# A recurrence step with all three gates from moving weights, in 64-column halves stacked in a column group's rows

## Chip, cores and metric

One Trainium2 chip, 8 cores, one program on all of them. Two cores share each of the four sequences. The metric is the device time of the slowest core, in microseconds.

## What is computed

```
def cell(h, x):
    gi = x @ W_ih + b_ih
    gh = h @ W_hh + b_hh
    r = sigmoid(i_r + h_r); z = sigmoid(i_z + h_z)
    n = tanh(i_n + r * h_n)
    return (1 - z) * n + z * h
h = scan(cell, cond, x)                  # 512 steps, D = 512
x = x + attention(h)                     # latent attention, 16 heads, causal
x = x + ffn(cond2(x, queries=cond))      # mixing, layer norm, ternary weights
```

Each core runs the whole recurrence of its sequence, 512 steps that depend on one another, and the attention of finished tiles between the steps. Weights and state are split into a high and a low fp16 part, so that a product of two float32 numbers is a sum of fp16 products.

## The kernel before

The state h lies with its 512 values as 128 rows by C = 4 columns. A step of the recurrence has these parts.

**TensorE** (`gate_inputs` L407 to L417, `step` on L419 to L447). For r and z the weights move and the state stands: the gates' 1024 columns are cut into 4 column groups of 256, each with its own 32 rows of `rz_bank`, and the stationary operand has two columns (a zero or first part, and the state part). L415 adds the input of the step by a one-hot column, four matmuls. L425 multiplies the low half of the weights with the first part of the state (4 chunks by 4 groups, 16 matmuls), L432 the high half with both parts (16). L616 are warming matmuls in steps without other work. For n the weights stand (128 x 128) and the state moves: L440 and L443, 16 matmuls each, with 2 and 4 columns, into `n_bank`, which already has the layout of the state, 128 rows.

**VectorE** (`step`, L953 to L985). L963 transposes r's 128 columns of `rz_bank` in blocks of 32, L964 and L966 z's two halves; L957 adds two rows of a gate (once for r, once for z). L971 is a scan over `n_bank` that computes bias + r times sum for all columns; L977 and L979 are scans of the new state, one into fp16 and one into float32, L982 makes its second fp16 part, L983 and L985 scale it for the next step and for the history.

**ScalarE** (`step` L760 to L771). tanh of r (L762), of z (L764), of n (L766), then `put_n` L775: the input of n for the next step, into `n_bank`.

The engines' queues are written out by hand. Each engine runs, for t = 0 to 511, its `step(t)` and its `between(t)` (TensorE: `between`, `gate_inputs`, `step`), and `between` holds all that is not recurrence, by tables of steps: input products of later tiles (`gi_rz` L367 from step 5, 56 steps; `gi_n`, 12 steps), folding of attention weights (16 heads of 3 steps each, FOLD_PACE), sums of absolute weights, and the attention units (`PHASES`: rotation L1038, exponent L819, normalisation L1052 and L1054, output halves L831). VectorE's low part of an input gate (L951) waits for ScalarE's high part (L758) of the same `between`. GpSimd makes the ternary weights meanwhile. After the loop come the last tile's attention, the mixing and the feed-forward part.

Waits around the change: `rz_mm` (transposes wait for L432), `r_and_s` (the n scan waits for L443 and for r's tanh, 2 a step), `h_done` (L425 waits for L977), `h_low` (L432 waits for L982), `turned` (the inputs of the next step wait for the transposes), `n_put`.

## Time and profile before

| | |
|---|---|
| median of three runs | 1711.0 us |
| all three | 1714.6, 1711.0, 1705.4 us |
| the profiled execution: time and span | 1705.4 us, span 1705.4 us (slowest core) |
| other cores of it | from 1694.3 us |
| TensorE busy, VectorE, ScalarE, GpSimd | 95%, 68%, 31%, 18% |

The profiled execution is the run of 1705.4 us; nothing lies around its span. Times in the tables below are microseconds from the span's start, ns where it says mean. "PE" is TensorE's matmul, "DVE" VectorE, "ACT" ScalarE. A TensorE row that holds several matmuls covers them from the first start to the last end; the ends are modelled.

### The profile page before, as it was taken

What the parts mean: (1) busy time and instruction counts of PE and PEld (TensorE: products, weight loads), DVE (VectorE), ACT (ScalarE), POOL (GpSimd) and SP (SyncE); (2) the same over time, 40 slices, a digit from 0 to 9 for tenths busy, and PEclk for the clock granted to TensorE, in tenths of its full rate; (3) what the DMA queues carried; (4) which work ended last, traced back from release to release, by engine and by line L of the source; (5) the groups of instructions that cost most, each with busy time, mean ns of one, the idle gap of its engine ahead of it and who ended that gap; (6) DMA issues with size and microseconds to landing.
All of it is one profiled execution on the core that took longest, in us unless ns stands there. A gap on an engine that the chain in (4) does not pass through costs nothing. (4 is left out here: it accounts for less than half of the span.)

```text
span 1705.4 us, 92153 instructions; the slowest of 8 cores (1694.3 to 1705.4 us)
## 1 busy us (share of the span) xinstructions
PE 1617.8 (95%) x40485; PEld 1205.4 (71%) x40485; DVE 1160.2 (68%) x6391; ACT 529.1 (31%) x2659; POOL 301.5 (18%) x303
## 2 busy tenths in 40 slices
PE   5999999999889999999998999999999999999998
PEld 2666687777656786667766778777877787777777
DVE  3666667776787677677677776777677766666443
ACT  3233344442222332123222332233223332333223
POOL 0000001000799305860066000000000000000000
PEclk9999999999988899689989999999999999999999
DMA  9011114430222101210011000000000000000400
GB/s 276 24 34 47 47 47 125 136 118 4 74 86 67 32 4 31 67 58 4 4 41 46 4 4 4 4 4 4 4 4 4 4 4 4 4 3 4 150 1 14
DMA packets 21095, 68.05 MB, mean 40 GB/s; under 512 B 5074, under 2 KB 7890, under 8 KB 20180
## 3 DMA queue, kind: packets, MB, share of 16 engines
q0 software_dynamic: 9984, 31.47, 6.0%
q1 hardware_dynamic: 10708, 30.68, 5.7%
q8 instruction: 317, 5.19, 1.3%
q14 instruction: 86, 0.70, 0.1%
HBM read 55.32 MB, written 6.82 MB: 36 GB/s over the span
## 5 line engine op out<-in xcount | busy, mean ns | idle before, releaser
L440 PEld LDWEIGHTS bank<-h_parts,late 128*128 128x128 f16 x8192 | 434.1, 96 | 121.3 <-issue 121.3
L440 PE MATMUL bank<-h_parts,late 128*128 128x2 f16 x8192 | 479.3, 165 | 0.0
L443 PE MATMUL bank<-h_parts,late 128*128 128x4 f16 x8192 | 472.6, 165 | 0.0
L443 PEld LDWEIGHTS bank<-h_parts,late 128*128 128x128 f16 x8192 | 439.5, 96 | 0.0
L762 ACT ACTIVATE n_coef<-pre 128x4 f32<-128x4 f32 x512 | 106.9, 209 | 985.0 <-DVE pre L957 985.0
L425 PE MATMUL bank<-late,h_parts 128*2 128x256 f16 x8192 | 329.2, 280 | 36.7 <-DVE h_parts L977 28.6
L963 DVE STREAM_TRANSPOSE turn<-bank 128x128 f32<-128x128 f32 x512 | 162.1, 317 | 265.5 <-PE bank L432 261.2
L432 PE MATMUL bank<-late,h_parts 128*2 128x256 f16 x8192 | 330.6, 282 | 8.3 <-DVE h_parts L982 8.0
L425 PEld LDWEIGHTS bank<-late,h_parts 128*2 128x2 f16 x8192 | 169.2, 83 | 111.1 <-DVE h_parts L977 84.6
L432 PEld LDWEIGHTS bank<-late,h_parts 128*2 128x2 f16 x8192 | 196.9, 86 | 56.7 <-DVE h_parts L982 20.1
L977 DVE TENSOR_TENSOR_SCAN h_parts<-h_coef,h_arg 128x32 f16<-128x32 f32 x512 | 125.0, 244 | 142.0 <-ACT h_arg L766 142.0
L957 DVE TENSOR_TENSOR pre<-turn 128x4 f32<-128x4 f32 x1024 | 184.8, 180 | 19.5
L1233 POOL TENSOR_TENSOR rms<-rms,minus_half 64x2 f32<-64x2 f32 (+1 forms) x7 | 4.9, 704 | 922.9 <-DVE rms L1004 922.9
L415 PE MATMUL bank<-late,onehot 128*2 128x256 f16 x2048 | 145.6, 274 | 13.2 <-DVE turn L966 10.8
L415 PEld LDWEIGHTS bank<-late,onehot 128*2 128x2 f16 x2048 | 45.6, 79 | 131.3 <-issue 92.2
L764 ACT ACTIVATE h_coef<-pre 128x4 f32<-128x4 f32 x512 | 107.0, 209 | 82.6 <-DVE pre L957 43.8
L966 DVE STREAM_TRANSPOSE turn<-bank 128x64 f32<-128x64 f32 x512 | 124.2, 243 | 0.0
L982 DVE TENSOR_TENSOR h_parts<-h_full,h_parts 128x4 f16<-128x4 f32 x512 | 112.0, 219 | 17.6
L1208 POOL DMA_DIRECT2D raw<-in_ffn x96 | 51.9, 540 | 348.7 <-ACT below L780 345.8
L979 DVE TENSOR_TENSOR_SCAN h_full<-h_coef,h_arg 128x32 f32<-128x32 f32 x512 | 108.0, 211 | 0.1
L766 ACT ACTIVATE h_arg<-n_sum 128x8 f32<-128x8 f32 x512 | 107.6, 210 | 0.2
L964 DVE STREAM_TRANSPOSE turn<-bank 128x64 f32<-128x64 f32 x512 | 105.9, 207 | 0.0
(186 smaller groups left out, 2182.8 us busy)
## 6 DMA issues: line engine op xcount, KB each, us to landing
raw<-in_ffn POOLq DMA_DIRECT2D x96, 256.0 KB, 3.1
fold_in<-in_fold SPq DMA_DIRECT2D x16, 576.0 KB, 4.5
tern_scratch<-tern_piece POOLq DMA_DIRECT2D x48, 128.0 KB, 2.1
late<-tern_scratch SPq DMA_DIRECT2D x3, 2048.0 KB, 15.7
wqk_mem<-in_w_hh SPq DMA_DIRECT2D x4, 768.0 KB, 11.8
wvo_mem<-in_w_ih SPq DMA_DIRECT2D x4, 768.0 KB, 15.9
w_rope_in<-in_w_rope SPq DMA_DIRECT2D x8, 192.0 KB, 5.0
x_t<-in_x_t SPq DMA_DIRECT2D x1, 1024.0 KB, 14.2
```

Source lines behind the costliest of these rows:

```text
L415: pe.matmul(rz_bank[32 * j:32 * j + 2, 0:2 * P], onehot[:, t % HALF_P, :], rz_in[:, t // HALF_P, j * 2 * P:j * 2 * P + 2 * P], start=True, ...
L425: pe.matmul(rz_bank[32 * j:32 * j + 2, 0:2 * P], h_parts[:, c, 6:8], w_low[:, c, j * 2 * P:j * 2 * P + 2 * P], start=False, stop=False, sk ...
L432: mm = pe.matmul(rz_bank[32 * j:32 * j + 2, 0:2 * P], h_parts[:, c, 4:6], w_high[:, c, j * 2 * P:j * 2 * P + 2 * P], start=False, stop=(c ...
L440: pe.matmul(n_terms[:, m, 1:5:2], w_low[:, c, RZ + m * P:RZ + m * P + P], h_parts[:, c, 6:7].to_broadcast([P, 2]), start=(m == 0 and c == ...
L443: mm = pe.matmul(n_terms[:, m, 1:5].rearrange("p (i s) -> p i s", i=2), w_high[:, c, RZ + m * P:RZ + m * P + P], h_parts[:, c, 4:6].unsque ...
L766: act.activation(h_arg[:, :, 1:4:2], n_sum[:, :, 5].unsqueeze(2).to_broadcast([P, C, 2]), ACT.Tanh, scale=0.5 / UP).then_inc(n_gate, 1)
L957: dve.tensor_tensor(pre[:, i], turn[:, i, :, 0], turn[:, i, :, 1], ALU.add).then_inc(signal, 1)
L963: dve.transpose(flat(turn[:, 0]), rz_bank[:, 0:P]).then_inc(turned, 1)
L966: dve.transpose(flat(turn[:, 1, C // 2:]), rz_bank[:, P + HALF_P:2 * P]).then_inc(turned, 1)
L977: dve.tensor_tensor_scan(flat(h_parts[:]), flat(h_coef[:]), flat(h_arg[:]), 0.0, ALU.mult, ALU.add).then_inc(h_done, 1)
L979: dve.tensor_tensor_scan(flat(h_full[:]), flat(h_coef[:]), flat(h_arg[:]), 0.0, ALU.mult, ALU.add).then_inc(h_done, 1)
L982: dve.tensor_tensor(h_parts[:, :, 4], h_full[:, :, 4], h_parts[:, :, 5], ALU.subtract).then_inc(h_low, 1)
```

## The change

All three gates' sums are made in one way, with the state standing and the weights moving. The 512 columns of a gate are cut into 4 column groups of 128, and a group's 128 columns into two halves of 64 (`sub`). Both halves go to the same 64 columns of the bank, in different rows of the group: the stationary operand of the second half has its columns shifted by two (four for n), with zeros ahead. So r takes 64 columns of `rz_bank`, z the next 64, and n 64 columns of `n_bank`.

- A step on TensorE has 16 + 16 small matmuls of inputs and n's bias, by one-hots (L415 was 4), 64 low, 64 high, and 32 + 32 for n, each with 64 columns; before 4, 16, 16 and 32. Warming matmuls are 3 for 4.
- VectorE transposes 64 columns for r, 64 for z, and, new, 64 for n, for which it waits for `n_mm`. L957's sums take rows of both halves. The scan of n reads the turned copy, 16 cells in place of 24; the scans of h have 20 in place of 32. L982 becomes one of 8 cells.
- ScalarE gets `copy_high` (the first part of h, again, for the high products; TensorE waits for `h_copied` beside `h_low`), and L983 and L985, which leave VectorE. `put_n` goes.
- Input products: n's gate is made as r's and z's, 84 steps from step 3 (7 tiles by 12) in place of 56 and 12; the weights' folding takes 2 steps a head for 3, with both `fold_vo` halves in one step.
- Set-up: the low half of the weights is made by one operation of VectorE (before by a subtraction there and a copy on ScalarE); the biases of all gates are spread by matmuls; five small loads in place of seven.

```diff
--- before.py
+++ after.py
+W_UP = 1024.0
...
-WARM = 4
+WARM = 3
...
+    gate_in = late[:, 2 * half_cols:].bitcast(F16).rearrange("p (t n) -> p t n", t=2 * NT)
+    n_coef = sb("n_coef", [P, C, 4])
+    n_sum = sb("n_sum", [P, C, 4])
+    turn = sb("turn", [P, 2, 2, 32])
+    turn_n = sb("turn_n", [P, 2 * 32])
     pre = sb("pre", [P, 2, C])
-    h_arg = sb("h_arg", [P, C, 8])
-    h_coef = sb("h_coef", [P, C, 8])
-    h_parts = sb("h_parts", [P, C, 8], F16)
-    h_full = sb("h_full", [P, C, 8])
+    h_arg = sb("h_arg", [P, C, STATE])
+    h_coef = sb("h_coef", [P, C, STATE])
+    h_parts = sb("h_parts", [P, C, CHUNK_CELLS], F16)
+    h_full = sb("h_full", [P, C, STATE])
     hist = sb("hist", [P, C, T])
 
-    bias_rows = flat(hist[:])[0:1, 0:2 * RZ].rearrange("p (i n) -> p i n", i=2)
+    h_out = flat(h_parts[:])[:, 0::STATE_CELL]
+    h_first = h_parts[:, :, 4 * STATE_CELL]
+    h_pairs = sb("h_pairs", [P, C, PAIR], F16)
+    h_rest, h_again = h_pairs[:, :, 4:PAIR:2], h_pairs[:, :, 5:PAIR:2]
+    bias_rows = [flat(hist[:])[0:1, 0:GATE_D], wvo_mem[0:1, GATES * C * D:GATES * C * D + GATE_D]]
 
...
-    RZ_STEP = [None] + [5 + 8 * (i - 1) for i in range(1, 2 * NT)]
-    N_STEP = [None] + [RZ_STEP[-1] + 8 + C * (i - 1) for i in range(1, NT)]
-    FOLD_STEP = N_STEP[-1] + C
-    FOLD_PACE = 3
+    GI_STEP = [None] + [3 + GATES * C * (i - 1) for i in range(1, 2 * NT)]
+    FOLD_STEP = GI_STEP[-1] + GATES * C + 1
+    FOLD_PACE = 2
...
+    r_turned, z_turned = (turn[:, i].rearrange("p k s -> p (k s)") for i in range(2))
+    n_put = turn_n[:].rearrange("p (y k s) -> p k y s", y=4, k=2)
+    n_terms = turn_n[:, 0:4 * C]
+    N_CONST = 5
...
-            sp.wait_ge(r_and_s, 2 * T)
-            sp.wait_ge(n_put, T)
+            sp.wait_ge(n_mm, T)
...
-                    pe.wait_ge(gi_rz_done, 2 * (t // HALF_P) + 2)
-                for j in range(4):
-                    pe.matmul(rz_bank[32 * j:32 * j + 2, 0:2 * P], onehot[:, t % HALF_P, :],
-                              rz_in[:, t // HALF_P, j * 2 * P:j * 2 * P + 2 * P], start=True, stop=False,
-                              skip_group_check=True)
+                    pe.wait_ge(gi_done, GATES * (t // HALF_P) + GATES)
+                tile, hot = t // HALF_P, onehot[:, t % HALF_P]
+                for gate in range(2):
+                    for sub in range(2):
+                        for j in range(4):
+                            pe.matmul(rz_bank[32 * j:32 * j + 4, gate * SUB:gate * SUB + SUB],
+                                      hot[:, HOT - 2 * sub:HOT - 2 * sub + 4],
+                                      gate_in[:, tile, cols(gate, j, sub)], start=(gate == 0 and sub == 0), stop=False,
+                                      skip_group_check=True)
+                for sub in range(2):
+                    for j in range(4):
+                        pe.matmul(n_bank[32 * j:32 * j + 8, 0:SUB], hot[:, HOT - 4 * sub:HOT - 4 * sub + 8],
+                                  hn_bias[:, cols(0, j, sub)], start=(sub == 0), stop=False, skip_group_check=True)
+                for sub in range(2):
+                    for j in range(4):
+                        pe.matmul(n_bank[32 * j:32 * j + 8, 0:SUB], hot[:, HOT - 2 - 4 * sub:HOT - 2 - 4 * sub + 8],
+                                  gate_in[:, tile, cols(2, j, sub)], start=False, stop=False, skip_group_check=True)
+
+            def cols(gate, j, sub):
+
+                first = gate * D + j * P + sub * SUB
+                return slice(first, first + SUB)
+
+            def gate_sums(gate, w, parts, cell, last=False):
+
+
+                for c in range(C):
+                    for sub in range(2):
+                        state = parts[:, c, cell - 1 - 2 * sub:cell + 1]
+                        for j in range(4):
+                            mm = pe.matmul(rz_bank[32 * j:32 * j + 2 + 2 * sub, gate * SUB:gate * SUB + SUB], state,
+                                           w[:, c, cols(gate, j, sub)], start=False, stop=(last and c == C - 1),
+                                           skip_group_check=True)
+                return mm
+
+            def new_sums(w, last=False):
+
+                for c in range(C):
+                    for sub in range(2):
+                        for j in range(4):
+                            mm = pe.matmul(n_bank[32 * j:32 * j + 4 + 4 * sub, 0:SUB], h_pairs[:, c, 4 - 4 * sub:],
+                                           w[:, c, cols(2, j, sub)], start=False, stop=(last and c == C - 1),
+                                           skip_group_check=True)
+                return mm
 
             def step(t):
 
 
                 pe.wait_ge(h_done, max(2 * t, 1))
-                for c in range(C):
-                    for j in range(4):
-                        pe.matmul(rz_bank[32 * j:32 * j + 2, 0:2 * P], h_parts[:, c, 6:8],
-                                  w_low[:, c, j * 2 * P:j * 2 * P + 2 * P], start=False, stop=False,
-                                  skip_group_check=True)
+                for gate in range(2):
+                    gate_sums(gate, w_low, h_parts, 4 * STATE_CELL)
 
                 pe.wait_ge(h_low, t + 1)
-                for c in range(C):
-                    for j in range(4):
-                        mm = pe.matmul(rz_bank[32 * j:32 * j + 2, 0:2 * P], h_parts[:, c, 4:6],
-                                       w_high[:, c, j * 2 * P:j * 2 * P + 2 * P], start=False, stop=(c == C - 1),
-                                       skip_group_check=True)
+                pe.wait_ge(h_copied, t + 1)
+                for gate in range(2):
+                    mm = gate_sums(gate, w_high, h_pairs, 5, last=True)
                 mm.then_inc(rz_mm, 1)
 
-                pe.wait_ge(n_put, t + 1)
-                for m in range(C):
-                    for c in range(C):
-                        pe.matmul(n_terms[:, m, 1:5:2], w_low[:, c, RZ + m * P:RZ + m * P + P],
-                                  h_parts[:, c, 6:7].to_broadcast([P, 2]), start=(m == 0 and c == 0), stop=False,
-                                  skip_group_check=True)
-                        mm = pe.matmul(n_terms[:, m, 1:5].rearrange("p (i s) -> p i s", i=2),
-                                       w_high[:, c, RZ + m * P:RZ + m * P + P],
-                                       h_parts[:, c, 4:6].unsqueeze(1).to_broadcast([P, 2, 2]), start=False,
-                                       stop=(m == C - 1 and c == C - 1), skip_group_check=True)
-                mm.then_inc(r_and_s, 1)
+                new_sums(w_low)
+                new_sums(w_high, last=True).then_inc(n_mm, 1)
 
...
                         fold_qk(head)
                     else:
-                        fold_vo(head, k - 1)
+                        fold_vo(head, 0)
+                        fold_vo(head, 1)
...
                 if t not in busy:
-                    stay_warm(rz_bank[0:1, 2 * P:4 * P], rz_in[:, 0, 0:2 * P], WARM)
+                    stay_warm(rz_bank[0:1, 2 * P:4 * P], gate_in[:, 0, 0:2 * P], WARM)
...
+            def copy_high(t):
+
+                if t > 0:
+
+                    act.wait_ge(n_mm, t)
+                act.activation(h_again, h_first.unsqueeze(2).to_broadcast([P, C, 2]), ACT.Copy).then_inc(h_copied, 1)
 
             def step(t):
                 act.wait_ge(r_pre, t + 1)
-                act.activation(n_coef[:, :, 3], pre[:, 0], ACT.Tanh, scale=0.5 / UP).then_inc(r_and_s, 1)
+                act.activation(n_coef[:, :, 2], pre[:, 0], ACT.Tanh, scale=0.5 / SUM_UP).then_inc(r_gate, 1)
                 act.wait_ge(z_pre, t + 1)
-                act.activation(h_coef[:, :, 2], pre[:, 1], ACT.Tanh, scale=-0.5 / UP).then_inc(z_gate, 1)
+                act.activation(h_coef[:, :, 2], pre[:, 1], ACT.Tanh, scale=-0.5 / SUM_UP).then_inc(z_gate, 1)
                 act.wait_ge(n_pre, t + 1)
-                act.activation(h_arg[:, :, 1:4:2], n_sum[:, :, 5].unsqueeze(2).to_broadcast([P, C, 2]), ACT.Tanh,
-                               scale=0.5 / UP).then_inc(n_gate, 1)
-                if (t + 1) % P == 0 and t + 1 < T:
-                    act.wait_ge(gi_n_done, ((t + 1) // P) * C + C)
-                if t + 1 < T:
-                    put_n(t + 1)
-
-            def put_n(t):
-
-                act.activation(n_terms[:, :, 5], n_in[:, t], ACT.Copy).then_inc(n_put, 1)
+                act.activation(h_arg[:, :, 1:4:2], n_sum[:, :, 3].unsqueeze(2).to_broadcast([P, C, 2]), ACT.Tanh,
+                               scale=0.5 / SUM_UP).then_inc(n_gate, 1)
+
+                act.wait_ge(h_done, 2 * t + 2)
+                copy_high(t + 1)
+                act.wait_ge(h_done, 2 * t + 3)
+                act.activation(h_arg[:, :, 0:3:2], h_full[:, :, 4].unsqueeze(2).to_broadcast([P, C, 2]), ACT.Copy,
+                               scale=1.0 / UP).then_inc(h_put, 1)
+                act.activation(hist[:, :, t], h_full[:, :, 4], ACT.Copy, scale=1.0 / UP).then_inc(h_kept, 1)
 
...
             def step(t):
                 def gate(i, signal):
 
-                    dve.wait_ge(turned, 3 * t + 1 + 2 * i)
-                    dve.tensor_tensor(pre[:, i], turn[:, i, :, 0], turn[:, i, :, 1], ALU.add).then_inc(signal, 1)
+                    dve.wait_ge(turned, 3 * t + 1 + i)
+                    rows = turn[:, i, :, 0:4].rearrange("p k (a s) -> p k a s", a=2)
+                    dve.tensor_tensor(pre[:, i].rearrange("p (k a) -> p k a", k=2), rows[:, :, :, 0], rows[:, :, :, 1],
+                                      ALU.add).then_inc(signal, 1)
 
 
 
                 dve.wait_ge(rz_mm, t + 1)
-                dve.wait_ge(h_put, t + 1)
-                dve.transpose(flat(turn[:, 0]), rz_bank[:, 0:P]).then_inc(turned, 1)
-                dve.transpose(flat(turn[:, 1, 0:C // 2]), rz_bank[:, P:P + HALF_P]).then_inc(turned, 1)
+                dve.transpose(r_turned, rz_bank[:, 0:SUB]).then_inc(turned, 1)
+                dve.transpose(z_turned, rz_bank[:, SUB:2 * SUB]).then_inc(turned, 1)
                 gate(0, r_pre)
-                dve.transpose(flat(turn[:, 1, C // 2:]), rz_bank[:, P + HALF_P:2 * P]).then_inc(turned, 1)
                 gate(1, z_pre)
-
-
-                dve.wait_ge(r_and_s, 2 * t + 2)
-                dve.tensor_tensor_scan(flat(n_sum[:]), flat(n_coef[:]), n_bank[:, 0:6 * C], 0.0, ALU.mult, ALU.add
+                dve.wait_ge(n_mm, t + 1)
+                dve.transpose(n_put, n_bank[:, 0:SUB]).then_inc(turned, 1)
+
+
+                dve.wait_ge(turned, 3 * t + 3)
+                dve.wait_ge(r_gate, t + 1)
+                dve.tensor_tensor_scan(flat(n_sum[:]), flat(n_coef[:]), n_terms, 0.0, ALU.mult, ALU.add
                                        ).then_inc(n_pre, 1)
 
 
                 dve.wait_ge(n_gate, t + 1)
                 dve.wait_ge(z_gate, t + 1)
-                dve.tensor_tensor_scan(flat(h_parts[:]), flat(h_coef[:]), flat(h_arg[:]), 0.0, ALU.mult, ALU.add
+                dve.wait_ge(h_put, t + 1)
+                dve.tensor_tensor_scan(h_out, flat(h_coef[:]), flat(h_arg[:]), 0.0, ALU.mult, ALU.add
                                        ).then_inc(h_done, 1)
                 dve.tensor_tensor_scan(flat(h_full[:]), flat(h_coef[:]), flat(h_arg[:]), 0.0, ALU.mult, ALU.add
                                        ).then_inc(h_done, 1)
                 dve.wait_ge(h_done, 2 * t + 3)
-                dve.tensor_tensor(h_parts[:, :, 4], h_full[:, :, 4], h_parts[:, :, 5], ALU.subtract).then_inc(h_low, 1)
-                dve.tensor_scalar(h_arg[:, :, 0:3:2], h_full[:, :, 4].unsqueeze(2).to_broadcast([P, C, 2]), 1.0 / UP, None,
-                                  ALU.mult).then_inc(h_put, 1)
-                dve.tensor_scalar(hist[:, :, t], h_full[:, :, 4], 1.0 / UP, None, ALU.mult).then_inc(h_kept, 1)
+                dve.tensor_tensor(h_rest, h_full[:, :, 4].unsqueeze(2).to_broadcast([P, C, 2]),
+                                  h_first.unsqueeze(2).to_broadcast([P, C, 2]), ALU.subtract).then_inc(h_low, 1)
 
...
         rows = w.shape[0]
-        r, z, n = (w[:, g * D:(g + 1) * D] for g in range(3))
+        return w.reshape(rows, GATES, 4, 2, 2, 32).transpose(0, 1, 2, 4, 3, 5).reshape(rows, GATE_D)
```

## Rows read from the trace of the kernel before

**Rows 1.** The page's head, its busy line, and the two queues that bring instructions.

```profile
span 1705.4 us, 92153 instructions; the slowest of 8 cores (1694.3 to 1705.4 us)
...
PE 1617.8 (95%) x40485; PEld 1205.4 (71%) x40485; DVE 1160.2 (68%) x6391; ACT 529.1 (31%) x2659; POOL 301.5 (18%) x303
...
q8 instruction: 317, 5.19, 1.3%
q14 instruction: 86, 0.70, 0.1%
...
```

**Rows 2.** Three stretches, L963 alone (stretch, length, busy us (x starts), granted clock, DMA).

```profile
...
38.70:390.00 351.30, 38.28 (x121) 1.00 0.24 74
390.00:926.00 536.00, 50.53 (x160) 0.90 0.14 41
...
926.00:1582.10 656.10, 73.05 (x231) 1.00 0.02 4
...
```

**Rows 3.** Timeline of VectorE over one plain step (start, us, engine, line, operation).

```profile
...
811.94 0.32 DVE L963 STREAM_TRANSPOSE turn<-bank 128x128 f32<-128x128 f32 x1 [0.69 <-PE bank L432]
812.18 0.21 DVE L964 STREAM_TRANSPOSE turn<-bank 128x64 f32<-128x64 f32 x1
...
812.38 0.24 DVE L966 STREAM_TRANSPOSE turn<-bank 128x64 f32<-128x64 f32 x1
812.65 0.17 DVE L957 TENSOR_TENSOR pre<-turn 128x4 f32<-128x4 f32 x1
812.82 0.20 DVE L971 TENSOR_TENSOR_SCAN n_sum<-n_coef,bank 128x24 f32<-128x24 f32 x1
813.30 0.23 DVE L977 TENSOR_TENSOR_SCAN h_parts<-h_coef,h_arg 128x32 f16<-128x32 f32 x1 [0.28 <-ACT h_arg L766]
...
813.67 0.18 DVE L982 TENSOR_TENSOR h_parts<-h_full,h_parts 128x4 f16<-128x4 f32 x1
...
813.83 0.17 DVE L985 TENSOR_SCALAR hist<-h_full 128x4 f32<-128x4 f32 x1
814.68 0.32 DVE L963 STREAM_TRANSPOSE turn<-bank 128x128 f32<-128x128 f32 x1 [0.68 <-PE bank L432]
...
```

**Rows 4.** Timeline of TensorE over the same step.

```profile
...
811.82 0.18 PE L440 MATMUL bank<-h_parts,late 128*128 128x2 f16 x1
...
812.62 0.17 PE L443 MATMUL bank<-h_parts,late 128*128 128x4 f16 x1
...
813.17 0.28 PE L415 MATMUL bank<-late,onehot 128*2 128x256 f16 x4
813.58 0.61 PE L425 MATMUL bank<-late,h_parts 128*2 128x256 f16 x16
814.01 0.61 PE L432 MATMUL bank<-late,h_parts 128*2 128x256 f16 x16
...
```

**Rows 5.** Groups by line: one of the four-matmul groups of the gate inputs (count | busy, mean ns).

```profile
...
L415 PE MATMUL bank<-late,onehot 128*2 128x256 f16 x2048 | 145.6, 274 | 13.2 <-DVE turn L966 10.8 <-DVE late L951 2.0
...
```

**Rows 6.** Timeline of ScalarE and VectorE around an exponent step and a rotation.

```profile
...
802.11 0.26 ACT L831 ACTIVATE rz_bias<-bank 128x128 f16<-128x128 f32 x1
...
802.94 0.15 DVE L1052 RECIPROCAL row_inv<-row_sum 128x1 f32<-128x1 f32 x1
...
803.51 0.32 DVE L963 STREAM_TRANSPOSE turn<-bank 128x128 f32<-128x128 f32 x1
...
805.47 0.92 DVE L1038 TENSOR_TENSOR q_rot<-bank,rope_q 64x64 f32<-64x64 f32 x4
...
```

**Rows 7.** Timeline of TensorE, one input product of the early steps.

```profile
...
135.74 1.08 PE L367 MATMUL bank<-wvo_mem,x_t 128*64 128x512 f32 x4
...
```

**Rows 8.** Groups by line: the low and the high part of an input gate.

```profile
...
L951 DVE TENSOR_TENSOR late<-lat_sq,late 64x512 f16<-64x512 f32 x15 | 10.3, 690 | 0.5
...
L758 ACT ACTIVATE late<-lat_sq 128x512 f16<-128x512 f32 x15 | 9.2, 614 | 3.0 <-DVE lat_sq L945 3.0
...
```

**Rows 9.** Timeline of VectorE in a step beside GpSimd's work.

```profile
...
742.37 1.11 DVE L982 TENSOR_TENSOR h_parts<-h_full,h_parts 128x4 f16<-128x4 f32 x1
...
```

More of the change, by code:

```diff
@@ L33 @@
 PRODUCTS = ((0, 0), (0, 1), (1, 0))
-LOW = 4096.0
-RZ = 2 * D
+W_UP = 1024.0
+SUM_UP = UP * W_UP
+GATES = 3
+GATE_D = GATES * D
+SUB = P // 2
+HOT = 6
+HOT_CELLS = HOT + 8
+STATE = 5
+STATE_CELL = 4
+CHUNK_CELLS = STATE * STATE_CELL
+PAIR = 8
 TW = 512
@@ L317, in _ @@
             load_wih(0)
-            for i, name in enumerate(("rz_bias", "rz_bias2")):
-                sp.dma_start(bias_rows[:, i], a[name]).then_inc(ld_const, 16)
-            for dst, src in ((ident, "ident"), (onehot, "onehot"), (n_bias, "n_bias"), (h0, "h0"), (hn_bias, "hn_bias")):
+            for row, name in zip(bias_rows, ("bias_in", "bias_state")):
+                sp.dma_start(row, a[name]).then_inc(ld_const, 16)
+            for dst, src in ((ident, "ident"), (onehot, "onehot"), (h0, "h0")):
                 sp.dma_start(dst[:], a[src]).then_inc(ld_const, 16)
@@ L395, in fold_vo @@
             def fold_vo(head, half):
-                if half == 0 and head == 0:
-                    pe.wait_ge(gi_n_done, C * NT)
-                elif half == 0:
+                if half == 0 and head > 0:
                     pe.wait_ge(vo_out, head)
@@ L662, in between @@
                         project_rope(g)
-            busy = set(range(RZ_STEP[1], FOLD_STEP + FOLD_PACE * NH))
+            busy = set(range(GI_STEP[1], FOLD_STEP + FOLD_PACE * NH))
             for at, parts in parts_at.items():
@@ L677, in _ @@
                 pe.wait_ge(ld_wih[c], 16)
-                for s in range(2):
-                    gi_rz(0, s, c)
-                for m, out in enumerate((rope_bank, s_bank, turn_bank, o_bank)):
-                    mm = pe.matmul(out[:, 0:P], w_ih[:, c, RZ + m * P:RZ + m * P + P], x_t[:, c, 0:P], start=(c == 0),
-                                   stop=(c == C - 1))
-                    if c == C - 1:
-                        mm.then_inc(gi_n_mm, 1)
-                if c == 0:
-                    pe.wait_ge(bias_added, 1)
-                    for s in range(2):
-                        mm = pe.matmul((rz_bank, n_bank)[s][:], ones[0:1, :], bias_rows[:, 0, s * 512:s * 512 + 512],
-                                       start=True, stop=True)
-                    mm.then_inc(bias_mm, 1)
+                for s in range(GATES):
+                    gi(0, s, c)
+                if c == 0:
+                    pe.wait_ge(bias_added, 2)
+                    for s, out in enumerate((rz_bank, n_bank, rope_bank)):
+                        pe.matmul(out[:], ones[0:1, :], bias_rows[0][:, s * D:s * D + D], start=True, stop=True)
+                    pe.matmul(o_bank[:], ones[0:1, :], bias_rows[1][:, 2 * D:], start=True, stop=True
+                              ).then_inc(bias_mm, 1)
             pe.wait_ge(bias_spread, 1)
+            pe.wait_ge(hn_split, 1)
             pe.wait_ge(ld_x[1], 16)
             pe.wait_ge(w_split[0], C)
-            pe.wait_ge(w_split[2], C)
+            pe.wait_ge(w_split[1], C)
             for t in range(T):
@@ L1080, in between @@
                 for tile in range(1, 2 * NT):
-                    for s in range(2):
-                        if t == RZ_STEP[tile] + C * s + C - 1:
-                            gi_rz(tile, s)
-                        elif t == RZ_STEP[tile] + C * s + C:
+                    for s in range(GATES):
+                        if t == GI_STEP[tile] + C * s + C - 1:
+                            gi(tile, s)
+                        elif t == GI_STEP[tile] + C * s + C:
                             gi_low_part(tile, s)
@@ L1166, in _ @@
             dve.wait_ge(bias_mm, 1)
[L1167 to L1169 removed]
+            for s, spread in enumerate((rz_bank, n_bank, rope_bank)):
+                copied = dve.tensor_copy(in_bias[:, s * D:s * D + D], spread[:])
+            copied.then_inc(bias_spread, 1)
+            dve.wait_ge(hn_high, 1)
+            dve.scalar_tensor_tensor(hn_bias[HALF_P:, :], o_bank[HALF_P:, :], UP, hn_bias[HALF_P:, :], ALU.mult, ALU.subtract
+                                     ).then_inc(hn_split, 1)
@@ L1170, in _ @@
             for c in range(2, C):
-                split_rest(c)
+                split_low(c)
             dve.wait_ge(bias_spread, 1)
-            for s in range(2):
-                gi_rz(0, s)
-            for s in range(2):
+            for s in range(GATES):
+                gi(0, s)
+            for s in range(GATES):
                 gi_low_part(0, s)
```

171 lines of the change are left out of this document (66 added, 105 removed).

## The prediction

> **What bounds the kernel now.** I read the head of the page first: of 1705.4 us, TensorE is busy 95%, VectorE 68%, ScalarE 31% [rows 1]. That share does not name the limit, since a step of the recurrence is one chain through three engines. So I counted steps: the first transpose of a step (L963) starts in 121 + 160 + 231 = 512 steps over 1543.4 us, 3.02 us each. They average 2.90 us up to 390 us, 3.35 between 390 and 926, 2.84 after that [rows 2]. In the middle the clock is granted at 0.90, elsewhere at 1.00. What lies outside the loop is 38.7 us before and 123.3 behind.
>
> Then I followed one plain step by the timeline [rows 3, 4]. From L963 at 811.94 the n scan starts 0.88 later, the state scan at 1.36, the low products at 813.58 (0.28 behind the state scan), the high products at 814.01 and the next L963 at 814.68: 2.74 us in all. The reader is to see two hand-overs. The high products do not wait for VectorE: they start when the low ones have streamed, 0.43 us for 16 matmuls. The n scan at 812.82 waits for nearly two things at once: VectorE's own row (the z sum starts at 812.65 and takes 0.17) and the 32 n matmuls, of which the first starts at 811.82, the last at 812.62, and one takes 0.17. After the state scan, VectorE has 0.53 us of own work to L985, and then 0.78 us free for other work.
>
> **The path of a changed step**, from the r transpose (Y = 0). The r transpose has 64 columns in place of 128: by L964 and L966 0.21 to 0.24 against 0.32 [rows 3]. The z transpose starts at 0.13 (about half of the 0.24 from L963 to L964). Sums wait for their transpose: 0.26 and about 0.41, by the 0.27 from L966 to its sum [rows 3]. The n transpose is new. It needs the n products; these follow the high ones with no change of array shape between them. Now that change costs about 0.12: L432 starts 0.67 ahead of L963, L440 0.12 ahead, 0.55 later, and the high products stream 0.43 of it [rows 3, 4].
>
> A group of four concurrent matmuls of 64 columns is priced at 29 ns: a quarter of the 0.43/4 = 108 ns of a group of 256 columns, plus 2 ns. The far bounds come from the same rows: 27 ns, a plain quarter, and 4 x 25 = 100 ns, from the 32 pairs of L440/L443, whose starts are 25 ns apart [rows 4]. I take the lower because L415 shows four matmuls in 0.28 us where one takes 0.27 [rows 4, 5]: between column groups the start costs a few ns. So low, high and n are 16 groups each, 0.46 us each; gate inputs and biases 8 groups, 0.23.
>
> From the last high group, result and hand-over take about 0.24 (0.19 for a short matmul, 0.05 to the transpose), so n is there at 0.46 + 0.24 - 0.24 = 0.46; the n transpose goes at 0.49 and the n scan 0.27 later at 0.76 (now 0.88). Scans of 16 and 20 cells in place of 24 and 32: 24 cells take 0.20, 32 cells 0.23 [rows 3], so I give 0.01 each. tanh follows at 0.99 and the state scan at 1.23 (now 0.48 from scan to scan), the low products at 1.49, high at 1.95, the last high group at 2.40, next Y at 2.64. The path gains **0.10 us** of 2.74: 0.12 before the n scan, 0.02 on scans, less 0.04, as low start to transpose takes 1.14 for 1.10.
>
> What hides the rest. The new copy on ScalarE (h_copied) starts behind the state scan at about 1.46 and ends at 1.65; the high products need it at 1.95: 0.3 spare. h_low, now 8 cells, ends at about 1.8, spare 0.15. The wait on both stands at the head of TensorE's high products, with only these, n and the next step's inputs behind it. The gate inputs wait for the n transpose (0.70), and with 0.23 plus three warming matmuls (0.32) end at 1.25, under 1.49; TensorE's other work of a step is hidden up to 1.0 us, as against 0.85 now.
>
> **Moved from VectorE to ScalarE** are the two scalings L983 and L985, 0.16 us of VectorE [rows 3]. VectorE is free from 1.70 in place of 1.96. That pays in steps where it is late now: L1038 takes 0.92 and ends 2.88 behind its step's L963 [rows 6], a step of 2.92; it becomes 2.66. But ScalarE's other work starts at 1.84 instead of 1.33, since it first waits for both state scans. In the step with the softmax exponent, ScalarE's L831 begins 1.40 ahead of the next L963, so 1.33 into the step; the exponent follows, VectorE's reciprocal at 802.94, and the normalisation ends just before 803.51 [rows 6]. Shifted by 0.5, that step becomes about 3.15. Per unit of six steps after 926 us: 4 x 0.09 + 0.25 + 0.1 - 0.4 = 0.3 gained, 0.06 a step.
>
> **By stage.** Up to 390 us: 84 steps with input products (before: 56 and 12). Their L367 takes 1.08 us [rows 7], of which 1.0 holds up what is behind, and now TensorE is the chain: 0.80 + 0.12 + 0.86 + 0.11 + 1.0 + 0.1 for changes of shape, 2.99; changed 0.46 x 3 + 0.23 + 1.0 + 0.1 = 2.7. In 21 of them VectorE's low part waits for ScalarE's high part (0.61 and 0.69, [rows 8]), which now starts 0.5 later: + 0.45. The 32 fold steps carry both halves and the same shift, with copies of up to 512 columns on ScalarE and the same on VectorE (so again up to 0.6 and 0.7): about 3.1 against 2.8 in 48. Sum 227 + 9 + 99 + 16 = 351 against 351.3: nothing gained. From 390 to 926, 160 steps at 0.08: 13 us; the steps beside GpSimd's work keep their stall (L982 takes 1.11 where it takes 0.18, [rows 3, 9]). After 926, 231 at 0.06: 14 us. Set-up: a third input gate adds 0.61 + 0.69 + 0.69 on two engines; ScalarE's four low copies of 1536 columns, three times L758's, go to VectorE, where they replace a subtraction: + 1, with ends from -3 to + 3. What is behind the loop stays. The loads lose two small ones (seven to five), under the weights' load; the last DMAs wait for the n products of the last step instead of two signals, at the same point. Sum - 27 + 1: **-26 us**, 1679 on the profiled execution. That one is 5.6 us under the median of the three runs, 1711.0, so I predict 1685.
>
> A step against this change: the Trainium skill, "TensorEngine Tiling (Array Packing)", Performance Considerations, says to take no tiling factor out of a dimension that is already small, as a matmul has about 60 cycles of overhead. By that rule 64 columns sit just above the overhead, and splitting them costs at most the 0.04 us above; read for every matmul, on its own, it is the first rival.
>
> **Rivals.**
> *TensorE cannot be fed* (slower). A step takes 224 pairs of load and matmul in place of 68 (and 3 warming ones for 4). The path decides from a group price of about 30.5 ns: 48 groups x 1.3 ns is the whole gain. The queues q8 and q14 brought 5.89 MB for 92153 instructions, 64 bytes each; q8's 317 packets used 1.3% of 16 engines' span, 1.12 us each for 16 KB [rows 1]. That is 256 instructions, 4.4 ns each if packets come one by one, 35 ns a group: + 0.28 us a step, + 117 net, 1828. At 25 ns a pair everywhere the n products take 1.6 us and low and high 3.2, a step is 1.6 + 0.27 + 0.47 + 0.26 + 3.2 + 0.24 = 6.0 us, and the kernel about 3230. For it: nothing in the trace runs denser than a pair in 25 ns for long. Against: L415's four matmuls starting within some 10 ns [rows 4, 5]. Chance 0.20, a quarter of that the hard form. The Trainium skill, "TensorE: Matmul & The Clock Gate", Part 1, gives about 25 ns as the least start-to-start time however few the columns; its Part 3 gives some 4 ns between concurrent tiles. The trace agrees with both in their own place, and has no long run of short tiles.
>
> *The clock falls* (slower). A plain step now streams 0.11 + 0.43 (warm) + 0.86 + 0.80 = 2.2 of 2.74, then 0.23 + 0.32 + 1.38 = 1.93 of 2.64. At the lower level, 1.2 GHz, 48 groups cost 24 ns more each: 1.15 us a step; a third of the 391 steps behind 390 us give + 150, 1835. For: 0.90 in the middle. Against: 1.00 in 926 to 1582 [rows 2]. Chance 0.08.
>
> *ScalarE eats the gain* (no change): if the exponent and fold steps lose 0.3 more, one in three steps, 0.05 to 0.06 a step, 1711. Chance 0.12. This is also the case that the change does not do what it says: transposes of half the width that save nothing, since L966 takes 0.24 for half of L963's 0.32.
>
> *It gives more*: if the 160 middle steps, where TensorE is slow, gain 0.3 each, by the shorter n phase (0.46 for 0.80 + 0.12) where TensorE is the chain, 0.22 x 160 = 35 us more: 1650. Chance 0.10.
>
> **How the numbers follow.** Forecast 0.50, with its own range 1665 to 1702. Faster by over 0.5% (under 1702.4, about what a measurement of this kernel can tell from no change) is 0.50 + 0.10; same 0.12; slower 0.20 + 0.08. The range goes from the larger gain, 1640, to the soft forms of both slower cases, 1835; the hard form and tails stay outside.
>
> **What would show it.** Plain steps of 2.64; 16 groups of four in 0.46 us, low and high; n scan 0.76 behind the r transpose; L1038's step at 2.66, the exponent's at 3.15; clock 1.00 after 926. A group above 31 ns, a gap of TensorE with "issue" in the middle of a phase, or a clock under 1.00 there would make it wrong.

## The result, and the profile after

The changed kernel takes 3698.4 us (median of 4 runs), the kernel before beside it 1712.8: ratio 2.164, 95% interval 2.155 to 2.172. I predicted 1685, with a range to 1835.

The head of the page of the changed kernel, its busy line, two rows of its 40 slices, and its instruction queue (before: [rows 1]):

```profile
span 3706.5 us, 252695 instructions; the slowest of 8 cores (3656.9 to 3706.5 us)
PE 2356.1 (64%) x120241; PEld 1882.5 (51%) x120241; DVE 1035.4 (28%) x5380; ACT 662.4 (18%) x3672; POOL 301.0 (8%) x303
PE   5666666665656666566666666666666666666679
PEclk7777777776667665666556566666666666667669
q8 instruction: 942, 15.43, 1.8%
```

TensorE is still the busiest engine, yet idle for a third of the span; nobody else is busy. q8, the queue that brings TensorE's instructions, has 942 packets where it had 317: 16.4 KB each, 256 instructions of 64 bytes (TensorE's 241256 loads, matmuls and waits on semaphores, divided by 256, are 942). The costliest groups of the same page (busy, mean ns of one, then idle before it and what ended most of that):

```profile
L454 PE MATMUL bank<-late,h_pairs 128*4 128x64 f16 (+1 forms) x32768 | 528.3, 223 | 566.5 <-issue 566.5
L444 PE MATMUL bank<-late,h_pairs 128*2 128x64 f16 (+1 forms) x32768 | 510.5, 221 | 388.0 <-issue 387.2
L444 PE MATMUL bank<-late,h_parts 128*2 128x64 f16 (+1 forms) x32768 | 562.5, 222 | 164.6 <-issue 159.1
L973 DVE STREAM_TRANSPOSE turn<-bank 128x64 f32<-128x64 f32 x512 | 127.9, 250 | 1623.5 <-PE bank L444 1623.4
```

VectorE waits 1623 us for TensorE in front of the r transpose (L973), and TensorE waits for nothing that another engine does: its idle time ends by "issue". The timeline of TensorE shows in what form:

```profile
2501.14 0.66 PE L444 MATMUL bank<-late,h_pairs 128*2 128x64 f16 x64
2501.62 0.41 PE L454 MATMUL bank<-late,h_pairs 128*4 128x64 f16 x27
2504.73 0.69 PE L454 MATMUL bank<-late,h_pairs 128*4 128x64 f16 x37 [2.70 <-issue]
```

Where instructions are there, 64 matmuls stream in 0.66 us, at the price I gave them: (0.66 - 0.22)/15 = 29 ns a group of four. The granted clock is 1.00 there; at 2508.60, where it is 0.50, the same 64 take 1.02 us, 53 ns a group. Then, in the middle of one line of n products, TensorE stands still for 2.70 us. I counted TensorE's instructions (loads, matmuls and waits on semaphores) from one hole to the next, a hole being over 1 us between two starts: of 653 counts 370 are exactly 256, 273 are 512 and 5 are 768. The 632 holes with the same line on both sides make 1317 us, from start to start. Nine in ten of them end 2.2 to 2.9 us after the start of q8's last packet. In the DMA view of 2500 to 2520 us q8 has 5 packets:

```profile
q8 instruction: 5, 0.08, 1.8%
```

That is one block per 4 us, with the DMA engines 1.8% busy for it. Over the loop (first to last r transpose, 3529.7 us) 930 packets start, one per 3.80 us; the closest two are 3.22 us apart.

Since nearly all holes lie a whole number of 256 instructions apart, the border between two blocks is known all through the program; call it a crossing. Around the rows above blocks begin at 2500.81, 2504.73 and 2508.47 us, and packets start at 2502.03 and 2505.78. So a packet starts about 1.2 us behind the first instruction of one block, and the first instruction of the next block comes 2.7 us behind the packet. Over the loop the first distance has a median of 1.15 us (1.05 to 1.75 for nine in ten), and at stalled crossings the second one of 2.50 (2.20 to 2.85). One packet starts near each crossing in before too (median 0.49 us behind it), though its crossings are 5.03 us apart. This reads as a chain: the next block is asked for when one begins, and only that one. It is read from the traces; no run changed it. It gives each block some 1.15 + 2.50 = 3.65 us, however short its instructions are and however long the blocks before it took.

The hole was in the trace of before too, where I did not look for it: in the first step, in the middle of the warming matmuls. Two lines of before's timeline of TensorE:

```profile
42.37 0.38 PE L616 MATMUL bank<-late,onehot 128*1 128x256 f16 x2
44.62 0.27 PE L616 MATMUL bank<-late,onehot 128*1 128x256 f16 x1 [1.88 <-issue]
```

### The profile page after: what moved, and what is told of

Its sections match the earlier page's. It is cut to its first block and busy times, and to the rows that moved or that the text cites. A ratio compares the mean times of both kernels' runs of the same rounds, so it can differ in the third digit from the quotient of the medians.

```text
span 3706.5 us, 252695 instructions; the slowest of 8 cores (3656.9 to 3706.5 us)
## 1 busy us (share of the span) xinstructions
PE 2356.1 (64%) x120241; PEld 1882.5 (51%) x120241; DVE 1035.4 (28%) x5380; ACT 662.4 (18%) x3672; POOL 301.0 (8%) x303
## 5 line engine op out<-in xcount | busy, mean ns | idle before, releaser
L454 PE MATMUL bank<-late,h_pairs 128*4 128x64 f16 (+1 forms) x32768 | 528.3, 223 | 566.5 <-issue 566.5
L444 PE MATMUL bank<-late,h_pairs 128*2 128x64 f16 (+1 forms) x32768 | 510.5, 221 | 388.0 <-issue 387.2
L454 PEld LDWEIGHTS bank<-late,h_pairs 128*4 128x4 f16 (+1 forms) x32768 | 427.4, 100 | 609.0 <-issue 609.0
L444 PE MATMUL bank<-late,h_parts 128*2 128x64 f16 (+1 forms) x32768 | 562.5, 222 | 164.6 <-issue 159.1
L444 PEld LDWEIGHTS bank<-late,h_pairs 128*2 128x2 f16 (+1 forms) x32768 | 412.3, 96 | 422.4 <-issue 420.8
L973 DVE STREAM_TRANSPOSE turn<-bank 128x64 f32<-128x64 f32 x512 | 127.9, 250 | 1623.5 <-PE bank L444 1623.4
L444 PEld LDWEIGHTS bank<-late,h_parts 128*2 128x2 f16 (+1 forms) x32768 | 446.0, 97 | 222.7 <-issue 197.5
L419 PE MATMUL bank<-late,onehot 128*4 128x64 f16 x8192 | 194.2, 222 | 102.8 <-issue 79.0
L429 PE MATMUL bank<-late,onehot 128*8 128x64 f16 x4096 | 151.6, 227 | 26.2 <-issue 26.0
L425 PE MATMUL bank<-hn_bias,onehot 128*8 128x64 f16 x4096 | 151.4, 227 | 23.9 <-issue 23.8
L379 PE MATMUL bank<-wvo_mem,x_t 128*64 128x512 f32 x384 | 151.8, 878 | 17.9 <-DMA wvo_mem<-in_w_ih 14.2
L983 DVE TENSOR_TENSOR_SCAN n_sum<-n_coef,turn_n 128x16 f32<-128x16 f32 x512 | 104.3, 204 | 19.6 <-DVE turn_n L978 1.1
## 6 DMA issues: line engine op xcount, KB each, us to landing
wvo_mem<-in_w_ih SPq DMA_DIRECT2D x4, 768.0 KB, 16.4
```

The lines of the kernel that those rows point to most:

```text
L379: mm = pe.matmul((q_bank, y_bank, s_bank)[s][half * HALF_P:half * HALF_P + HALF_P, :], x_t[:, c, tile * HALF_P:tile * HALF_P + HALF_P], w_ ...
L419: pe.matmul(rz_bank[32 * j:32 * j + 4, gate * SUB:gate * SUB + SUB], hot[:, HOT - 2 * sub:HOT - 2 * sub + 4], gate_in[:, tile, cols(gate, ...
L425: pe.matmul(n_bank[32 * j:32 * j + 8, 0:SUB], hot[:, HOT - 4 * sub:HOT - 4 * sub + 8], hn_bias[:, cols(0, j, sub)], start=(sub == 0), stop ...
L429: pe.matmul(n_bank[32 * j:32 * j + 8, 0:SUB], hot[:, HOT - 2 - 4 * sub:HOT - 2 - 4 * sub + 8], gate_in[:, tile, cols(2, j, sub)], start=Fa ...
L444: mm = pe.matmul(rz_bank[32 * j:32 * j + 2 + 2 * sub, gate * SUB:gate * SUB + SUB], state, w[:, c, cols(gate, j, sub)], start=False, stop= ...
L454: mm = pe.matmul(n_bank[32 * j:32 * j + 4 + 4 * sub, 0:SUB], h_pairs[:, c, 4 - 4 * sub:], w[:, c, cols(2, j, sub)], start=False, stop=(las ...
```

## Experiments

Theory S: TensorE is fed one block of 256 instructions per 3.7 to 3.9 us, whatever they are, and the time is the number of blocks times that once 256 instructions would take less. Rivals: the columns that the array streams (C), the lower clock, the stacked layout, the scalings moved to ScalarE.

**short_cols**: the changed kernel with most columns taken away.

```diff
-    mm = pe.matmul(rz_bank[32 * j:32 * j + 2 + 2 * sub, gate * SUB:gate * SUB + SUB], state,
-                   w[:, c, cols(gate, j, sub)], start=False, stop=(last and c == C - 1),
+    mm = pe.matmul(rz_bank[32 * j:32 * j + 2 + 2 * sub, gate * SUB:gate * SUB + 1], state,
+                   w[:, c, cols(gate, j, sub)][:, 0:1], start=False, stop=(last and c == C - 1),
...
-    mm = pe.matmul(n_bank[32 * j:32 * j + 4 + 4 * sub, 0:SUB], h_pairs[:, c, 4 - 4 * sub:],
-                   w[:, c, cols(2, j, sub)], start=False, stop=(last and c == C - 1),
+    mm = pe.matmul(n_bank[32 * j:32 * j + 4 + 4 * sub, 0:1], h_pairs[:, c, 4 - 4 * sub:],
+                   w[:, c, cols(2, j, sub)][:, 0:1], start=False, stop=(last and c == C - 1),
```

> The changed kernel with every low, high and n matmul moving 1 column in place of 64, so that most of the sums are left out; the same number of instructions. Theory S (TensorE's instructions come in blocks of 256, one block per 3.2 to 3.9 us, and that sets the pace): 942 blocks as before, so 3550 to 3750 us, hardly faster. Rival C (the streaming of the columns, at a clock that has fallen to 0.68, is what costs): 48 groups of four lose some 26 to 53 ns each, 1.3 to 2.5 us a step, so 2400 to 3050 us.

Measured 3633.9 us (one run), 942 packets. 192 matmuls a step without 63 of their 64 columns give back 64 us of 3698. Array time is not the bound.

**pad_64** and **pad_16**: the kernel before with empty pairs, 64 or 16 a step, behind the gate inputs.

```diff
+ for i in range(64):
+     pe.matmul(rz_bank[32 * (i % 4):32 * (i % 4) + 1, 2 * P:2 * P + 1], onehot[:, 0, 0:1],
+               rz_in[:, 0, 0:1], start=False, stop=False, skip_group_check=True)
```

> The kernel before with 64 more matmuls a step in the free time ahead of the low products, each of 1 column into an unused column of the bank: 128 more instructions, 0.45 us of array time by groups of four in 29 ns, under the free time. Theory S: 317 + 256 blocks of 256 in place of 317; in the loop some 560 blocks at 3.75 us are 2100 us, so 2200 to 2350 us in all, with gaps of TensorE 256 instructions apart. Rival C (columns and clock), and a plain reading of array time: within 1700 to 1800 us.

> The kernel before with 16 more pairs of a one-column load and a one-column matmul a step, into columns of the r and z bank that nobody reads. Theory S: about 317 + 64 = 381 blocks; over the 1543 us of the loop that is some 4.1 us each, above the 3.75 that a block takes where nothing else holds it, so nearly no change, plus 0 to 50 us, where the same pairs four times as many cost 634 us. If each added pair costs its own time on TensorE (634/64 = 9.9 us a run for each), plus 158 us, 1870.

pad_64: 2346.4 us, ratio 1.375 (1.355 to 1.394), 573 packets. Where instructions are there, its 64 pairs stream in 0.69 us, beside the gate inputs:

```profile
1503.15 0.69 PE L703 MATMUL bank<-late,onehot 128*1 128x1 f16 x64
```

So 512 x 0.69 = 353 us would be their whole price if each lay on the path, and some 635 were paid. Only part of that is supply: 177 of 562 crossings have a gap of over 0.6 us, and all gaps at crossings make 231 us, against 9 in before. The rest is the pairs' own time and the lower clock (0.795; L425 takes 1.04 us there, 0.61 in before), not separated; so the time is within S's range in part by luck. pad_16: 1746.2 us, ratio 1.022 (1.018 to 1.027): 35 us for a quarter of the pairs, where a price per pair asks 158. The cost has a threshold, as S says: with 371 blocks in 1572 us, one per 4.24 us, supply hardly holds the kernel, and only 4 of its 370 crossings have a gap of over 0.6 us.

**pad_loads**: the same 128 instructions, all of them weight loads.

```diff
+ for i in range(128):
+     pe.ldweights(onehot[:, 0, 0:1])
```

> The kernel before with 128 more weight loads of one column a step and no matmul with them: again 128 more instructions. Theory S: the same as with 64 pairs, 2200 to 2350 us. Rival F (a floor of about 25 ns for each matmul, whatever its size): no matmul is added, so 1700 to 1800 us, where 64 pairs would give 1.6 us a step less the free 0.5, about 2270.

3295.6 us, ratio 1.931 (1.923 to 1.938): a miss of both theories. From its page, and its timeline of loads and matmuls:

```profile
PEclk7555555555555555555555555555555555555569
q8 instruction: 573, 9.39, 1.2%
```

```profile
1500.73 1.62 PEld L703 LDWEIGHTS <-onehot 128*1 128x1 f16 x128 [0.43 <-issue]
```

```profile
1502.37 1.02 PE L425 MATMUL bank<-late,h_parts 128*2 128x256 f16 x16 [1.57 <-issue]
```

The packets are those of pad_64, but one per 5.56 us: this kernel is not held by q8. Loads one behind the other take about 12.7 ns each, 1.62 us a step, while one-column pairs spread over four column groups took (0.69 - 0.17)/63 = 8.3 ns for load and matmul together. TensorE had no matmul in that time, and the granted clock is 0.53 over most of the run, the lower level (1.2 GHz), so L425's 16 matmuls take 1.02 us, where they take 0.61 in a plain step of before. How the 1586 us split between the loads and the clock was not separated, and the run says nothing on S. It was badly chosen: to pad a queue, the padding must cost nothing in the array.

**Layouts between before and after.** Three kernels with part of the change. **rz_joint**: as changed, but the r and z sums of one half in one matmul of 128 columns.

```diff
-    mm = pe.matmul(rz_bank[32 * j:32 * j + 2 + 2 * sub, gate * SUB:gate * SUB + SUB], state,
-                   w[:, c, cols(gate, j, sub)], start=False, stop=(last and c == C - 1),
+    mm = pe.matmul(rz_bank[32 * j:32 * j + 2 + 2 * sub, 0:P], state, w[:, c, both(j, sub)],
+                   start=False, stop=(last and c == C - 1), skip_group_check=True)
```

> The changed kernel, with the r and z sums of one 64-column half in one matmul of 128 columns: the same stacking, the same columns streamed, the same transposes and scans, but 152 pairs of load and matmul a step for 224. If TensorE is bound by how its instructions are brought in (theory S), the time follows the blocks of 256 instructions on q8: 942 less 72 x 2 x 512 / 256 = 288, so about 654, at 3.75 to 3.9 us each, so 2500 to 2750 us, and the hole at each block stays. If the stacked layout itself (more rows in a column group, narrower transposes) or the moved scalings cost the time, pairs taken away without a column less change little: above 3300.

**n_stacked**: r and z as before (the first line below), n as changed. **n_wide**: that, and n by moving weights in 128 columns, not stacked (the second). Both have the scalings on ScalarE.

```diff
+    mm = pe.matmul(rz_bank[32 * j:32 * j + 2, 0:2 * P], parts[:, c, cell - 1:cell + 1],
+                   w[:, c, j * 2 * P:j * 2 * P + 2 * P], start=False, stop=(last and c == C - 1),
...
+    mm = pe.matmul(n_bank[32 * j:32 * j + 4, 0:P], h_pairs[:, c, 4:PAIR],
+                   w[:, c, 2 * D + j * P:2 * D + j * P + P], start=False, stop=(last and c == C - 1),
```

> The changed kernel with r and z as before the change (four column groups of 256 columns, 16 matmuls for low and 16 for high), and only n by moving weights in stacked halves of 64 columns: 116 pairs a step. Theory S: about 317 + 48 x 4 = 509 blocks, at 3.75 to 3.9 us each in the loop, and 160 us around it, so 2000 to 2150 us. If only the number of columns and the chain of a step set the time (my sum of before, with TensorE fed), 1690 to 1780.

> The changed kernel without the stacking: r and z as before (256 columns a group), n by moving weights of 128 columns; all that moved to ScalarE stays moved. 76 pairs a step for 224. Theory S: about 350 blocks in the loop, 1300 us, are no limit; the path is 2.74 us and 0.1 to 0.25 for the n transpose of 128 columns behind the z transpose, less in steps where VectorE was late: 1700 to 1850 us. A rival by which moving the weights for n, or the work moved to ScalarE, costs the time: over 2500 us.

Times: rz_joint 2650.7 us, n_stacked 2097.1, n_wide 1750.8, each in the range that S gave and outside its rival's. All runs of S but pad_loads together. The loop is that of the profiled run's slowest core, from first to last r transpose; "loop per block" divides it by the packets of q8 that start in it; "stalled" is the share of its crossings with over 0.6 us between two starts (of the places between other instructions at most 0.3% have that); the clock is the mean that it was granted. The kernel before took 1708.7 to 1712.8 us beside the different runs.

| kernel | time, us | blocks in all | loop, us | loop per block | stalled | clock |
|---|---|---|---|---|---|---|
| before | 1712.8 | 317 | 1543.3 | 5.03 | 1% | 0.963 |
| n_wide | 1750.8 | 350 | 1586.2 | 4.67 | 2% | 0.975 |
| pad_16 | 1746.2 | 381 | 1571.6 | 4.24 | 1% | 0.964 |
| n_stacked | 2097.1 | 510 | 1921.3 | **3.84** | 84% | 0.979 |
| pad_64 | 2346.4 | 573 | 2172.3 | **3.86** | 31% | 0.795 |
| rz_joint | 2650.7 | 654 | 2460.7 | **3.82** | 86% | 0.895 |
| after | 3698.4 | 942 | 3529.7 | **3.80** | 84% | 0.680 |
| short_cols | 3633.9 | 942 | 3449.8 | **3.71** | 88% | 0.521 |

From 510 blocks on the loop takes 3.7 to 3.9 us a block, for wide and for one-column matmuls, for stacked and unstacked rows, and for clocks between 0.52 and 0.98. In four of these five kernels 84% to 88% of the crossings stall; pad_64, at 31%, shares the figure but not the whole cause. rz_joint streams the columns of the changed kernel through its transposes and scans; 72 pairs fewer a step take 288 blocks and 1048 us away, 3.64 us a block. Other traffic hardly matters: in the changed kernel's stretches at 40 to 100 GB/s the median from packet to packet is 3.86 us, below 8 GB/s 3.78. What n_stacked and rz_joint take more than before in the loop, 378 and 917 us, is no more than their gaps at crossings, 487 and 925. In the changed kernel those gaps are 1489 of the 1986 us more; the rest, in longer work between the crossings at the lower clock, was not taken apart.

**moved_scalings**: the kernel before with only L983 and L985 on ScalarE.

```diff
+    act.wait_ge(h_done, 2 * t + 3)
+    act.activation(h_arg[:, :, 0:3:2], h_full[:, :, 4].unsqueeze(2).to_broadcast([P, C, 2]), ACT.Copy,
+                   scale=1.0 / UP).then_inc(h_put, 1)
+    act.activation(hist[:, :, t], h_full[:, :, 4], ACT.Copy, scale=1.0 / UP).then_inc(h_kept, 1)
...
-    dve.tensor_scalar(h_arg[:, :, 0:3:2], h_full[:, :, 4].unsqueeze(2).to_broadcast([P, C, 2]), 1.0 / UP, None,
-                      ALU.mult).then_inc(h_put, 1)
-    dve.tensor_scalar(hist[:, :, t], h_full[:, :, 4], 1.0 / UP, None, ALU.mult).then_inc(h_kept, 1)
```

> The kernel before with only the two scalings of the state (L983 and L985) moved from VectorE to ScalarE, as the change does; the wait on what they write stands ahead of the state scan. My steps of the prediction: a rotation step falls from 2.92 to about 2.66, the step with the softmax exponent rises to about 3.15, an early step with an input product may rise by 0.45; in all 1690 to 1720. The rival, ScalarE late with its other work in most steps: above 1735.

1738.0 us, ratio 1.017 (1.015 to 1.019): a loss, outside my 1690 to 1720 and where the rival was (above 1735). The exponent step, from the timelines of ScalarE and VectorE:

```profile
997.00 0.21 ACT L773 ACTIVATE h_arg<-h_full 128x8 f32<-128x8 f32 x1 [0.34 <-DVE h_full L983]
997.11 0.19 ACT L775 ACTIVATE hist<-h_full 128x4 f32<-128x4 f32 x1
997.21 0.26 ACT L835 ACTIVATE rz_bias<-bank 128x128 f16<-128x128 f32 x1
997.37 0.47 ACT L823 ACTIVATE fold_in<-bank,negmax 128x256 f32<-128x256 f32 x1
```

```profile
995.27 0.32 DVE L966 STREAM_TRANSPOSE turn<-bank 128x128 f32<-128x128 f32 x1 [0.50 <-PE bank L432]
997.50 0.29 DVE L1060 TENSOR_TENSOR rz_bias<-bank,rz_bias 128x128 f16<-128x128 f32 x1 [0.32 <-ACT rz_bias L835]
997.96 0.16 DVE L1053 RECIPROCAL row_inv<-row_sum 128x1 f32<-128x1 f32 x1 [0.16 <-ACT fold_in L823]
998.16 0.35 DVE L1055 TENSOR_SCALAR fold_in<-fold_in,row_inv 128x256 f32<-128x256 f32 x1
998.43 0.31 DVE L966 STREAM_TRANSPOSE turn<-bank 128x128 f32<-128x128 f32 x1
```

ScalarE's other work (L835, L823) starts 1.94 us into the step instead of 1.33. The normalisation holds VectorE, and the step lasts 3.16 us where it lasted 2.73. The rotation steps go from 2.91 to 2.67. Step by step against before: 104 steps lose over 0.3 us, 57.3 together; 76 gain over 0.15, 29.5 together. So ScalarE is late in one step of five, not in most, as the rival had it.

**n_wide_dve**: n_wide with the scalings on VectorE again (the diff above the other way round).

> The kernel with n by moving weights in undivided groups of 128 columns and r and z as before (76 pairs a step, 350 blocks, under what q8 can bring), and with the two scalings back on VectorE. It shows what the new n phase is worth without them. If the parts add, it lies below the run with the scalings on ScalarE (1750.8, ratio 1.0255) by what they cost alone on the kernel before (1.7%, 27 us): about 1722, ratio 1.000 to 1.012. By my steps of the prediction (n scan 0.12 earlier in a step) it would be faster than before, under 1690. If the earlier ScalarE work was no part of that loss, 1745 or more.

1734.0 us, ratio 1.014 (1.011 to 1.017): above the sum of the parts (1722), below the rival, and slower than before. One plain step on VectorE:

```profile
1011.50 0.32 DVE L956 STREAM_TRANSPOSE turn<-bank 128x128 f32<-128x128 f32 x1 [0.71 <-PE bank L436]
1011.74 0.27 DVE L957 STREAM_TRANSPOSE turn<-bank 128x128 f32<-128x128 f32 x1
1012.13 0.31 DVE L961 STREAM_TRANSPOSE turn_n<-bank 128x128 f32<-128x128 f32 x1
1012.48 0.19 DVE L966 TENSOR_TENSOR_SCAN n_sum<-n_coef,turn_n 128x16 f32<-128x16 f32 x1
1014.30 0.32 DVE L956 STREAM_TRANSPOSE turn<-bank 128x128 f32<-128x128 f32 x1 [0.71 <-PE bank L436]
```

The n scan starts 0.98 behind the r transpose (before 0.88), the step takes 2.80. There is no idle time between the first four rows on VectorE (the sums at 1011.94 are between them): two transposes, two sums and the new transpose are its own row, and that row is the path, not TensorE. In n_stacked, with n's 64 columns, the n scan comes at 0.91 and the fastest steps take 2.73, as before. In rz_joint and in the changed kernel, with all transposes narrow, it comes at 0.84 in the steps where TensorE is fed. Four rows of VectorE in rz_joint:

```profile
2405.63 0.25 DVE L971 STREAM_TRANSPOSE turn<-bank 128x64 f32<-128x64 f32 x1 [2.62 <-PE bank L445]
2405.94 0.27 DVE L965 TENSOR_TENSOR pre<-turn 128x4 f32<-128x4 f32 x2
2406.19 0.25 DVE L976 STREAM_TRANSPOSE turn_n<-bank 128x64 f32<-128x64 f32 x1
2406.48 0.19 DVE L981 TENSOR_TENSOR_SCAN n_sum<-n_coef,turn_n 128x16 f32<-128x16 f32 x1
```

## Why the prediction was wrong

**The step that failed is the price of supply** in the first rival: "4.4 ns each if packets come one by one". I took a packet's transfer time, 1.12 us, for the time from one packet to the next. What counts is the chain from one block to the next, some 1.15 us to the packet's start and 2.5 from there to the first instruction. The trace of before has the distance too, as starts of q8's packets: never under 3.28 us apart. At 3.8 us for 256 instructions it is 14.8 ns each, 119 ns for four pairs where the array wants 29. The changed loop needs 930 blocks in 511 steps, 1.82 a step, so 6.9 us a step, and that is what it takes. Before needs 0.60 a step, 2.3 us of its 3.0: a quarter from the limit on the average, and over it in places: the pause in the first step. The forecast itself, 1685, had nothing for supply. "Against: L415's four matmuls starting within some 10 ns" was no evidence, since four instructions say what the array can take and nothing on a long run of them. The hard form of the rival, 3230 at a chance of 0.05, was near in time only: it put 25 ns on each pair at the array, where pairs went at 7 to 9 ns when they were there.

The Trainium skill, "Runtime: NRT & Kernel Launch", Instruction fetch mechanics, says that the sequencer fetches the next 16 KiB block of 256 instructions while it executes the current one, and calls the cost of crossing a block "mostly hidden". The blocks of 256, and one packet near each crossing, agree with the trace. The cost doesn't in this kernel: it asks for more than 256/3.8 = 67 instructions a us, and 84% of its crossings are gaps of over 0.6 us. The measurement decides. The Trainium skill, "TensorE: Matmul & The Clock Gate", Part 1, gives 25 ns as the least from start to start; pairs that alternate between the four column groups went at 7 to 9 ns here.

**Group price**, 29 ns: met in the changed kernel where it is fed at the higher clock (29 in the rows above). Whole n phases without a pause took 32 to 38 a group in rz_joint and n_stacked, over the 31 that I had named as a limit: 16 groups at 34 are 0.08 us more than at 29.

**Plain step 2.64**: never reached, and only in part for want of supply. The n scan was to come at 0.76; fed it comes at 0.84, because the n transpose waits for VectorE's own two transposes and two sums (0.56 in place of my 0.49). So the gain before the n scan is 0.04, not 0.12. With n_stacked at 2.73 for 2.73 nothing of the 0.10 was shown, and no run had the changed layout with supply to spare.

**Moved scalings**: the sizes were right (rotation step 2.67 for 2.66, exponent step 3.16 for 3.15, early step + 0.33 for + 0.45), the sum was not. I added the rotation's gain to gains that belonged to the narrow transposes; alone the move loses 0.43 - 0.24 = 0.19 us per six steps at first (0.60 - 0.24 in later ones), and 0.74 in each of nine steps after the 462nd, for which I had no term. So a changed kernel that could be fed would most likely have missed 1685 too, though no run shows one: the rival "ScalarE eats the gain" had this mechanism, at 0.12.

**Clock**: it fell (0.680 in the mean), but it is not the cause: short_cols, at nearly the lower level throughout (0.521), is 64 us faster than the changed kernel, and n_stacked stalls at 0.979. That it fell because TensorE stands still for a third of the time is argued, not shown.

**Early steps and set-up** could not be read: they lie under the supply. (In my sum for the first 390 us the last 16 us stand for 121 - 84 - 32 = 5 steps; at 2.64 they would be 13.)

## What to carry to other kernels

Count instructions per step beside busy time: blocks of 256 on the engine's instruction queue, and the least distance between the starts of two packets, not a packet's duration or the queue's share of the DMA engines. Splitting a matmul into narrower ones is free only while that count stays below; here the limit is 67 x 2.74 = some 180 instructions on TensorE in a plain step, and before uses 307 x 256/511 = 154 in the mean. The mean is not enough: with one block asked for at a time, any 256 instructions in a row that would pass in under some 3.7 us end in a stall. When a step is moved to another engine, sum the steps that lose and those that gain by kind, and don't book a neighbour's gain to it.

## What was unexpected of the hardware

- TensorE got one block of 256 instructions per 3.71 to 3.86 us (median 3.61 to 3.78, the closest 3.21) in five kernels, at clocks from 0.52 to 0.98, while q8 used under 2% of the DMA engines. The traces show the distance as a chain of 1.15 us from a block's first instruction to the next packet's start, and 2.5 from there to that packet's first instruction; it is the same at half the clock (1.15 and 2.44 in short_cols). What those two times consist of stays open.
- The pause is all or nothing: instructions at 4 ns each until the block is used up, then nothing, for up to 2.9 us in most pauses, shown as "issue".
- 128 loads in a row took 12.7 ns each, and left the granted clock at the lower level (0.53) for the rest of the loop.
